# Tile 0 projected in fp32 before it is mixed, column sums from summed weight chunks, two output buffers and eight early mix matrices

## What was changed

The first tile's rows of x, transposed on the host, are put behind each of the four chunks of the weight matrix. TensorE multiplies them with the unsplit fp32 weights in eight matmuls (`first_tile`) that stand between the matmuls of the attention network, in the place of some of the matmuls that keep TensorE busy; the result, v0, is copied to SBUF and multiplied by tile 0's mix matrix. GpSimd adds the four raw weight chunks, and two fp32 matmuls with a matrix of ones give the column sums, in the place of sixteen fp32r matmuls. Tiles 0 to 7 use two pairs of output banks in turn, later tiles three. Mix matrices of eight tiles are laid out early, the other 24 in four portions during tiles 0 to 3. The order of loads changes, and the low parts of the weights are made by other engines and at other places.

```diff
-    EARLY = 4
+    EARLY = 8
...
+    def out_buffer(t):
+        return t % 2 if t < EARLY else (2, 0, 1)[(t - EARLY) % BUFS]
...
             sp.dma_start(cond_sb[:, :], cond).then_inc(cond_in, 16)
+            for c in range(C):
+                w = proj.shape[1] // C
+                sp.dma_start(proj_raw[:, c, :], proj[:, c * w:(c + 1) * w]).then_inc(proj_in[c], 16)
             sp.dma_start(wk_sb[:, :], wk).then_inc(wk_in, 16)
             sp.dma_start(const_sb[:, :], consts).then_inc(const_in, 16)
...
             load(1)
+            load(2)
             sp.dma_start(lb_raw[:, :], lora_b).then_inc(lb_in, 16)
+            load(0)
...
+            pool.wait_ge(proj_lo_done[0], 1)
+            pool.wait_ge(proj_in[0], 16)
+            pool.wait_ge(proj_in[1], 16)
+            nc.gpsimd.tensor_tensor(proj_sum[:, :, :], raw(0), raw(1), ALU.add).then_inc(proj_added, 1)
+            for c in range(2, C):
+                pool.wait_ge(proj_in[c], 16)
+                pool.wait_ge(proj_added, c - 1)
+                nc.gpsimd.tensor_tensor(proj_sum[:, :, :], proj_sum[:, :, :], raw(c),
+                                        ALU.add).then_inc(proj_added if c < C - 1 else proj_sum_done, 1)
+            lo_proj(2)
...
             dve.wait_ge(abias_mm, 1)
             for s in range(SPT):
...
+            lo_proj(1)
+            dve.wait_ge(agg_mm, 1)
+            dve.wait_ge(mixm_zeroed, 1)
+            lay_out_mix(slice(0, EARLY), quadrants).then_inc(mixm_dve, 1)
+            dve.wait_ge(v0_mm, 2)
+            nc.vector.tensor_copy(v0[:, 1, :], ps_out(0)[:, 1, 0:HALF]).then_inc(v0_dve, 1)
...
+            def first_tile(c, h):
+                if h == 0:
+                    pe.wait_ge(proj_in[c], 16)
+                mm = nc.tensor.matmul(ps_out(0)[:, h, 0:HALF], proj_raw[:, c, 2 * HALF:], proj_raw[:, c, h * HALF:(h + 1) * HALF],
+                                      start=(c == 0), stop=(c == C - 1), skip_group_check=True)
...
-            keep_busy(4)
+            keep_busy(2)
+            first_tile(0, 0)
             pe.wait_ge(h0_done, 1)
             nc.tensor.matmul(ps_h1, w1, h0[:, :], start=True, stop=True).then_inc(h1_mm, 1)
-            keep_busy(3)
+            first_tile(0, 1)
             pe.wait_ge(h1_done, 1)
             nc.tensor.matmul(ps_lg, h1[:, :], w2, start=True, stop=True).then_inc(lg_mm, 1)
-            keep_busy(7)
+            for c in range(1, C - 1):
+                for h in range(2):
+                    first_tile(c, h)
             pe.wait_ge(att_done, 1)
             pe.wait_ge(const_in, 16)
             nc.tensor.transpose(ps_attT, att[:, :], ident).then_inc(att_mm, 1)
-            keep_busy(2)
+            first_tile(C - 1, 0)
...
+            first_tile(C - 1, 1)
+            pe.wait_ge(abias_done, SPT)
+            pe.wait_ge(proj_sum_done, 1)
+            for h in range(2):
+                mm = nc.tensor.matmul(ps_csum[:, h, :], ones[:, :], proj_sum[:, h, :], start=True, stop=True)
+            mm.then_inc(csum_mm, 1)
...
+            pe.wait_ge(mixm_act, 1)
+            pe.wait_ge(mixm_dve, 1)
             mix(1)
-            project(0, 3 * C, 6 * C).then_inc(proj_mm, 1)
+            pe.wait_ge(v0_act, 1)
+            pe.wait_ge(v0_dve, 1)
+            for h in range(2):
+                mm = nc.tensor.matmul(ps_out(0)[:, h, 0:HALF], mixm[:, 0, :], v0[:, h, :], start=True, stop=True,
+                                      skip_group_check=True)
+            mm.then_inc(proj_mm, 1)
             mix(2)
```

More of the change, by code:

```diff
@@ L24, in adaln_ffn_program @@
     K = wk.shape[0]
-    HALF = proj.shape[1] // C // 2
+    HALF = (proj.shape[1] // C - P) // 2
     ER = lora_b.shape[0]
@@ L31, in adaln_ffn_program @@
     NG = CH // OG
-    POOL_CHUNKS, DVE_CHUNKS = (0, 2), (1, 3)
-    EARLY = 4
+    EARLY = 8
     LAST = TILES - 1
@@ L36, in adaln_ffn_program, with last_in_buffer @@
     BUFS = 3
+    def out_buffer(t):
+        return t % 2 if t < EARLY else (2, 0, 1)[(t - EARLY) % BUFS]
+    def last_in_buffer(t):
+        return max((u for u in range(t) if out_buffer(u) == out_buffer(t)), default=None)
     ctx = ExitStack()
@@ L49, in adaln_ffn_program @@
         y_lo = sb("y_lo", [P, 2, C, P], F32R)
-        proj_raw = sb("proj_raw", [P, C, 2, HALF])
+        proj_raw = sb("proj_raw", [P, C, 2 * HALF + P])
+        proj_sum = sb("proj_sum", [P, 2, HALF])
+        v0 = sb("v0", [P, 2, HALF])
         proj_hi = sb("proj_hi", [P, C, 2, HALF], F32R)
@@ L56, in adaln_ffn_program @@
         csum = sb("csum", [P, 2, HALF])
-        ones_r = sb("ones_r", [P, P], F32R)
+        ones = sb("ones", [P, P])
         warm_r = sb("warm_r", [P, 2 * P], F32R)
@@ L100, in ps_out @@
         def ps_out(t):
-            b = 2 * (t % BUFS)
+            b = 2 * out_buffer(t)
             return ps_o_all[:, b:b + 2, :]
@@ L105, in ps_gT, with raw @@
             return ps_out(t)[:, 0, HALF:HALF + P]
+        def raw(c):
+            return proj_raw[:, c, 0:2 * HALF].rearrange("p (h n) -> p h n", h=2)
         def route_scratch(bank, first):
@@ L114, in adaln_ffn_program @@
         ps_h0, ps_h1, ps_lg = ps_y_all[:, 0, 0:B], ps_y_all[:, 1, 0:B], ps_y_all[:, 0, 128:128 + K]
-        ps_attT, ps_abias = ps_y_all[0:K, 1, 128:128 + B], ps_o_all[:, 0, 0:B]
-        ps_warm = ps_o_all[:, 1, 0:2 * P]
+        ps_attT, ps_abias = ps_y_all[0:K, 1, 128:128 + B], ps_o_all[:, 3, 384:384 + B]
+        ps_warm = ps_o_all[:, 3, 0:2 * P]
         ps_csum = ps_o_all[:, 2:4, 0:HALF]
@@ L127, in adaln_ffn_program @@
         agg_mm, mixm_zeroed, mixm_act, mixm_dve = (sem(n) for n in ("agg_mm", "mixm_zeroed", "mixm_act", "mixm_dve"))
-        proj_hi_done, csum_mm, csum_done = (sem(n) for n in ("proj_hi_done", "csum_mm", "csum_done"))
+        proj_hi_done, csum_mm = sem("proj_hi_done"), sem("csum_mm")
+        csum_small_done, csum_base_done = sem("csum_small_done"), sem("csum_base_done")
+        proj_added, proj_sum_done = sem("proj_added"), sem("proj_sum_done")
+        v0_mm, v0_act, v0_dve = sem("v0_mm"), sem("v0_act"), sem("v0_dve")
         proj_lo_done = [sem(f"proj_lo_done{c}") for c in range(C)]
@@ L133, in adaln_ffn_program @@
         y_mm, y_hi_done, y_lo_done = sem("y_mm"), sem("y_hi_done"), sem("y_lo_done")
-        y_half_mm, y_half_hi, y_half_lo = (sem(n) for n in ("y_half_mm", "y_half_hi", "y_half_lo"))
         proj_mm, g_done, gT_mm, gT_hi_done, gT_lo_done = (sem(n) for n in ("proj_mm", "g_done", "gT_mm", "gT_hi_done", "gT_lo_done"))
@@ L154, in _ @@
             sp.dma_start(cond_sb[:, :], cond).then_inc(cond_in, 16)
+            for c in range(C):
+                w = proj.shape[1] // C
+                sp.dma_start(proj_raw[:, c, :], proj[:, c * w:(c + 1) * w]).then_inc(proj_in[c], 16)
             sp.dma_start(wk_sb[:, :], wk).then_inc(wk_in, 16)
             sp.dma_start(const_sb[:, :], consts).then_inc(const_in, 16)
[L157 to L161, removed]
             load(1)
+            load(2)
             sp.dma_start(lb_raw[:, :], lora_b).then_inc(lb_in, 16)
+            load(0)
             sp.dma_start(b_base[:, :], b_row.broadcast_to([P, D])).then_inc(b_row_in, 16)
-            for t in range(2, TILES):
+            for t in range(3, TILES):
                 load(t)
@@ L177, in _ @@
             nc.gpsimd.memset(warm[:, :], 0.0).then_inc(warm_set, 1)
-            nc.gpsimd.memset(ones_r[:, :].bitcast(F32), 1.0).then_inc(ones_set, 1)
+            nc.gpsimd.memset(ones[:, :], 1.0).then_inc(ones_set, 1)
             nc.gpsimd.memset(warm_r[:, :].bitcast(F32), 0.0).then_inc(ones_set, 1)
@@ L184, in residual @@
             def residual(t):
-                pool.wait_ge(y_mm, t + 1)
+                if t == 0:
+                    pool.wait_ge(x_in[0], 16)
+                else:
+                    pool.wait_ge(y_mm, t)
                 pool.wait_ge(ab_row_done, t + 1)
@@ L191, in residual, with lo_proj @@
                 nc.gpsimd.tensor_tensor(xs[:, t, :], xs[:, t, :], b_base[:, :], ALU.add).then_inc(x_sum_done, 1)
-            for c in POOL_CHUNKS:
+            def lo_proj(c):
                 pool.wait_ge(proj_hi_done, c + 1)
-                nc.gpsimd.tensor_tensor(proj_lo[:, c, :, :], proj_raw[:, c, :, :],
-                                        proj_hi[:, c, :, :].bitcast(F32), ALU.subtract).then_inc(proj_lo_done[c], 1)
+                nc.gpsimd.tensor_tensor(proj_lo[:, c, :, :], raw(c), proj_hi[:, c, :, :].bitcast(F32),
+                                        ALU.subtract).then_inc(proj_lo_done[c], 1)
+            pool.wait_ge(proj_lo_done[0], 1)
[8 more added lines that the diff above has]
+            lo_proj(2)
             pool.wait_ge(abias_done, SPT)
-            pool.wait_ge(csum_done, 1)
+            pool.wait_ge(csum_small_done, 1)
             pool.wait_ge(cond_in, 16)
@@ L207, in _ @@
                                     ALU.add).then_inc(zb_done, 1)
-            pool.wait_ge(lb_hi_done, 1)
```

(95 more changed lines are left out.)

## The program it belongs to

```python
h = gelu(embedding @ W0 + b0); h = gelu(h @ W1 + b1)        # exact gelu, embedding is cond_128
att = softmax(h @ W2 + b2)                                  # one row of 8 weights per sample
agg_w = einsum('bk,koi->boi', att, weight)                  # one 32x32 mix matrix per sample
agg_b = att @ bias_k
c = einsum('boi,bih->boh', agg_w, x) + agg_b[:, :, None]    # x is 128 samples x 32 x 512
base = c @ W_base.T + b_base
weights = sparsemax(c @ W_router.T + b_router)              # 8 experts
out = x + base + einsum('bser,bse,ero->bso', c @ lora_A, weights, lora_B)
```

## Where the time went without the edit

| | |
|---|---|
| median of three runs | 193.85 us (192.22 to 193.89) |
| the profiled execution | 192.38 us, span 190.6 us |
| busy share of the span | TensorE 96%, VectorE 56%, GpSimd 49%, ScalarE 32% |
| chain that ended last, TensorE's share | 91% |
| mean granted TensorE clock | 0.988 of full speed |

### Profiler output for the unedited kernel

The page is one execution under the profiler, slowest core; times in us unless marked ns, Lnnn a source line. Parts: engine busy times, 40 slices in busy tenths (PEclk is TensorE's granted clock), DMA queues, the critical chain, the costliest instruction groups (busy, mean ns, idle before and its releaser), DMA issues.

```text
span 190.6 us, 3478 instructions
## 1 busy us (share of the span) xinstructions
PE 183.0 (96%) x1325; PEld 180.8 (95%) x1325; DVE 105.8 (56%) x382; ACT 60.4 (32%) x126; POOL 92.7 (49%) x80
## 2 busy tenths in 40 slices
PE   6799979999999999999999999999999999999993
PEld 6689879999999999999999999999999999999992
DVE  0387865566555555556655655555566565555573
ACT  3855913333223322333322332233332233223320
POOL 8253734444555554354455555444445555544453
PEclk9978999999999999999999999999999999999998
DMA  5999997111111101111111110111111111011113
GB/s 158 339 328 394 384 387 283 63 55 55 55 58 55 50 15 48 57 55 60 55 55 55 58 52 14 47 55 55 55 58 57 55 56 57 17 39 58 55 55 110
DMA packets 10543, 19.15 MB, mean 100 GB/s; under 512 B 1176, under 2 KB 1688, under 8 KB 10528
## 3 DMA queue, kind: packets, MB, share of 16 engines
q1 hardware_dynamic: 10528, 18.95, 27.6%
HBM read 10.56 MB, written 8.39 MB: 99 GB/s over the span
## 4 chain that ended last, share of the span: by engine, by line
PE 91%; DVE 3%; ACT 2%; DMA 1%; POOLq 1%; POOL 1%; issue 1%; DVEq 0%
PE ps_o L440 57%; PE ps_y L428 15%; PE ps_o L451 11%; PE ps_o L446 2%; PE ps_o L467 2%; DMA cond_sb<-cond_dram 1%; DVE mixm L304 1%; PE ps_o L423 1%; POOLq L39 1%; PE ps_y L508 1%; POOL xs L188 1%; ACT L251 1%; PE ps_o L516 1%; PE ps_o L403 0%; PE ps_y L408 0%
## 5 line engine op out<-in xcount | busy, mean ns | idle before, releaser
L188 POOL TENSOR_TENSOR xs<-xs,ab_row 128x512 f32<-128x512 f32 x32 | 41.2, 1288 | 80.7 <-ACT ab_row L228 80.7
L440 PE MATMUL ps_o<-proj_hi,y_hi 128*128 128x324 f32 x248 | 62.2, 332 | 0.0
L440 PE MATMUL ps_o<-proj_hi,y_lo 128*128 128x324 f32 x248 | 57.0, 312 | 0.0
L440 PE MATMUL ps_o<-proj_lo,y_hi 128*128 128x324 f32 x248 | 57.0, 311 | 0.0
L379 DVE TENSOR_TENSOR xs<-ps_o,xs 128x512 f32<-128x512 f32 x31 | 21.4, 691 | 41.6 <-PE ps_o L451 41.6
L191 POOL TENSOR_TENSOR xs<-xs,b_base 128x512 f32<-128x512 f32 x32 | 40.8, 1275 | 4.6
L217 ACT CAST y_hi<-ps_y 128x512 fp32r<-128x512 f32 x31 | 18.2, 588 | 74.1 <-PE ps_y L428 74.1
L440 PEld LDWEIGHTS ps_o<-proj_hi,y_lo 128*128 128x128 f32 x248 | 41.6, 188 | 0.0
L440 PEld LDWEIGHTS ps_o<-proj_lo,y_hi 128*128 128x128 f32 x248 | 41.0, 188 | 0.0
L440 PEld LDWEIGHTS ps_o<-proj_hi,y_hi 128*128 128x128 f32 x248 | 39.7, 190 | 0.2
L428 PE MATMUL ps_y<-mixm,xs 128*128 128x128 f32 x256 | 34.7, 279 | 0.1
(11 more groups left out here) (89 smaller groups left out, 145.0 us busy)
## 6 DMA issues: line engine op xcount, KB each, us to landing
xs<-x_in_dram SPq DMA_DIRECT2D x32, 256.0 KB, 9.4
out_dram<-xs SPq DMA_DIRECT2D x31, 256.0 KB, 2.0
proj_raw<-proj_dram SPq DMA_DIRECT2D x4, 324.0 KB, 4.7
lb_raw<-lora_b_dram SPq DMA_DIRECT2D x1, 256.0 KB, 5.9
b_base<-b_row_dram SPq DMA_DIRECT2D x1, 256.0 KB, 7.5
out_dram<-xs SPq DMA_DIRECT2D x2, 128.0 KB, 1.8
cond_sb<-cond_dram SPq DMA_DIRECT2D x1, 205.0 KB, 2.8
const_sb<-consts_dram SPq DMA_DIRECT2D x1, 68.0 KB, 2.3
```

What stands on the lines that cost most here:

```text
L188: nc.gpsimd.tensor_tensor(xs[:, t, :], xs[:, t, :], ab_row[:, t % 2, :], ALU.add).then_inc(x_ab_done, 1)
L440: mm = nc.tensor.matmul(ps_out(t)[:, h, 0:HALF], a[:, t % 2, c, :], b[:, c, h, :], start=(m < 2), stop=(m >= 6 * C - 2), skip_group_check= ...
```

## Timing with the edit

Run time went down by 3.0%.

The changed kernel took 187.57 us (median of four runs, 186.42 to 188.50) beside 193.03 us for the kernel before: ratio 0.9702, 95% interval 0.965 to 0.9755. In a second comparison it took 188.86 us beside 192.32 us, ratio 0.9799 (0.9767 to 0.9831). So it is faster by 2 to 3%, and the two comparisons, of one program, differ by about a per cent. The ratios are of fast runs, which leaves out two of the ten runs of the kernel with the late layouts put back, and they are not the quotients of the medians beside them (0.972 and 0.982 here).

What follows compares the result with a forecast made beforehand. TensorE was taken to bound the kernel, without pause from tile 2's projection at 28.90 us; 10.5 us removed less 5.8 added (1.5, 3.2, 1.1) gave a 4.7 us gain, forecast 189.2 us, range 187.2 to 191.8.

Steps and rivals of the forecast that it cites:

- The gain is the shift of tile 2's projection start: TensorE never pauses from 28.90 us on, so the change is worth how much earlier tile 2's projection starts: net 4.7 us.
- Removed: 3.3 us of column sums, 3.6 of tile 0's pieces, 2.0 of its mix, and a stand of 1.64 before its transpose: Before tile 2's projection, sixteen column-sum matmuls, 24 projection pieces, a half-clock mix and a TensorE stand go: 10.5 us together.
- Fp32 matmuls and their waits for weight chunks push the attention matmuls by 1.5 us: Fp32 matmuls that fit no gap, with in-order chunk waits, move the attention matmuls from 8.89 to about 10.4: plus 1.5 us.
- 3.2 us between the attention matmuls and tile 1's mix, for VectorE's layouts and GpSimd's adding: Before tile 1's mix, VectorE's copies, low parts and doubled layouts, and GpSimd's adds at about 1.84 a chunk: plus 3.2 us.
- An fp32 matmul of 324 columns takes 0.56, tile 0's two mixing matmuls 1.1: On TensorE before tile 2's projection: twelve fp32 matmuls at 0.56 us, 6.8 in all; tile 0's two mixing matmuls add 1.1.
- The two output buffers do not bind: Two output buffers should cost no wait, since finishing a tile ends before the next mix does; no size given.
- The strongest way to not faster: half clock and late chunks: TensorE's fp32 stretch at lower clock, blocked on late chunks: 6.8 us more, 196.0 us; chances 0.09 within 1%, 0.04 slower.

Runs made afterwards that it cites:

- the first four kernels: Kernel before with new layouts alone, 192.03 us, or plus column sums, 191.30; changed kernel with late layouts put back, 193.33, or sixteen column-sum matmuls put back, 188.00.

## Review

### Why the prediction was right, and where its steps missed

The forecast was 189.2 us (187.2 to 191.8); measured were 187.57 us beside 193.03, and 188.86 us beside 192.32 in a second comparison. The main cause is that tile 2's projection, from which on TensorE works without a pause at 5.3 us a tile, starts earlier: at 25.28 us instead of 28.90 in the profiled executions, whose spans differ by 3.9 us. Two parts of the change are needed for it together. With the late mix matrices laid out again ahead of tile 0's routing, the kernel took 193.33 us beside 193.80 for the kernel before, ratio 0.998, so nothing was left; with the new placing of the layouts alone on the kernel before, it took 192.03 us, ratio 0.989; and all of the change but tile 0's fp32 projection gave 191.30 us, also 0.989. Placing and fp32 projection together, with the old sixteen column-sum matmuls, gave 188.00 us, ratio 0.972.

Below, the first profile is the profiled execution of the changed kernel at 188.50 us, the second the one of the same program taken again, at 189.69 us.

- *The gain is the shift of tile 2's projection start.* Right: 3.6 of the 3.9 us.
- *Removed: 3.3 us of column sums, 3.6 of tile 0's pieces, 2.0 of its mix, and a stand of 1.64 before its transpose.* Right to 0.1 us as a subtraction from the kernel before (the two lots of eight column sums took 1.67 and 1.49, so 3.2), and the stand is indeed gone. But the 2.04 us of the mix were its price at half clock; at full clock a mix takes 0.89, so 1.1 us of the term were the clock's, and the half-clock stretch did not go: it fell on other work. And 1.64 is too small as the worth of moving the layouts once tile 0 comes earlier: with the layouts put back, TensorE stood 3.50 us and then ran at half clock, 1.5 us more, and the spans of the two differ by 4.9 us. A part of those 3.50 us comes from how they were put back, eight portions in a row (4.08 us) where the kernel before had five (2.92).
- *Fp32 matmuls and their waits for weight chunks push the attention matmuls by 1.5 us.* Mis-sized in the first profile: they began at 11.41 instead of 8.89, 2.5 us later; in the second they began at 10.39, the forecast 1.5. In the first TensorE waited 0.9 us for loads ahead of them, 0.6 for weight chunks and 0.3 for the identity, in the second for none. Putting the small constants' loads ahead of the chunks made the first fp32 matmul wait until 5.97 us and moved the attention transpose to 12.34; the kernel took 189.37 us beside 188.86.
- *3.2 us between the attention matmuls and tile 1's mix, for VectorE's layouts and GpSimd's adding.* Right in size: 3.5 us in the first profile (13.61 to 17.12) and 3.2 in the second (12.60 to 15.76). In the second VectorE's layouts were what held it, as forecast: they ended at 15.66, the mix began at 15.76; with the late layouts put back it was 16.44 and 16.53, with the constants first 17.48 and 17.58. In the first profile they ended at 15.92, and TensorE was busy until 17.12 with a last fp32 projection (1.38) and the column sums (2.14), mostly at half clock. GpSimd's adding did not bind there: it took 1.6 a chunk, not 1.84, and was done at 12.91.
- *An fp32 matmul of 324 columns takes 0.56, tile 0's two mixing matmuls 1.1.* Right: 0.55 at 10.86 us, and 1.09. The Trainium skill, FP8 and Floating Point Precision, section TensorE Precision Notes, says that true fp32 makes four passes through the array; the trace agrees roughly, 0.55 beside 0.149 for an fp32r piece of the same size.
- *The two output buffers do not bind.* Right: from 22 to 70 us the first profile has no wait of TensorE.
- *The strongest way to not faster: half clock and late chunks.* Both came in the first profile, and cost a part of the gain: the last fp32 projection and the column sums took 3.5 us, and 1.8 us at full clock in the kernel with the constants first. Of these 1.7 us some 1.1 were lost, an estimate: the mix could not have begun before VectorE's layouts ended at 15.92. In the second profile the half clock fell on the three mixes behind the sums, which took 5.5 us in place of 2.9.

The sum of the forecast was a gain of 4.7 us, 10.5 removed less 5.8 added. In the profiled pair the same terms measure 10.4 and 7.1 (2.5, 3.5 and 1.1), and shorter pieces, such as the transpose, another 0.3, which makes the 3.6. So the term that missed is the start of the attention matmuls, by 1.0 us. The spans differ by 3.9, the medians by 5.5 and 3.5: the error of the sum is no larger than what differs from one comparison to the next, and that 189.2 lies so near the two medians is in part luck.

What the column sums bring is open. With the sixteen matmuls put back the kernel took 188.00 us, ratio 0.972, between the 0.970 and 0.980 of the change; the sums themselves took 3.68 us in place of 2.14, but that execution waited for no load and began its attention matmuls 1.4 us earlier than the first profile. What the order of loads and the two output buffers bring was not measured apart.

### What to carry to other kernels

Removing work from a busy engine pays only up to the next wait: before a prologue is shortened, look for what other engines still do in front of the first use, and move it behind. With the late layouts put back in one piece, TensorE stood 3.50 us where it had stood 1.64 before the change. Where matmuls that only keep TensorE busy are replaced by useful ones in an in-order queue, each can become a wait for its data, ahead of the critical chain (0.6 us in one execution, none in another, and 1.1 where the weight chunks were loaded behind the constants). The last load that the chain of waits names need not be what binds: the identity landed at 10.46 us, 0.2 us after TensorE's own queue had run out (7.84 + 2.45 = 10.29), and moving it ahead, at the price of later weight chunks, gained nothing.

### What the runs showed of the hardware that was not expected

In the kernel with the late layouts put back, after TensorE had stood 3.50 us, the granted clock went from 1.00 to 0.50, that is from 2.4 to 1.2 GHz, some 0.3 us before 26.00 by the mean of 0.85 over 24.90 to 26.00, and came back between 28 and 30 us. The Trainium skill, TensorE: Matmul & The Clock Gate, section "Part 1: The HAM clock gate", says that activity releases a throttled clock and idle time brings the throttle back; this stand agrees. But the clock also fell where TensorE had been busy. In the profile of the change taken a second time (stretch, length, busy and count, granted clock, DMA share, GB/s):

```profile
12.00:13.40 1.40, 1.40 (x9) 1.00 1.06 404
13.40:15.70 2.30, 1.56 (x4) 0.58 1.05 403
15.70:20.00 4.30, 4.24 (x14) 0.50 1.06 388
```

In the kernel with the constants first, which had waited 1.1 us for its first chunk, the granted clock reads 1.00 for the whole span. So in these runs idle time alone does not tell where the half-clock stretch falls, and it moved between executions of the same program: 13 to 17 us in one, 13 to 20 in the other.

The granted clock also reads 1.00 at the very start, where the matmuls say otherwise: the pair of fp32 records at 4.58 us took 1.42, the same pair at 9.85 took 0.55; with the constants first a pair at 7.89 took 1.08 and one at 12.44 took 0.55. In the first microseconds the durations, not the clock's column, tell the speed. Nor does the mean granted clock rank whole executions: of the 19 runs of the kernel before that stand beside the first four kernels, the four with a mean of 1.000 are the slowest (194.4 to 194.6 us). No trace of those four was kept, so why is open.

VectorE's making of a low part (128x648) took 0.83 us beside an idle GpSimd, but from 1.66 to 2.13 in six executions (the kernel before, the change again and four of the others) in which GpSimd was at work on a tensor of that size when it began, and it ended 0.7 us after GpSimd's instruction each time. In the change taken again:

```profile
11.15 1.55 POOL L211 TENSOR_TENSOR proj_lo<-proj_raw,proj_hi 128x648 fp32r<-128x648 f32 x1
...
11.72 1.68 DVE L315 TENSOR_TENSOR proj_lo<-proj_raw,proj_hi 128x648 fp32r<-128x648 f32 x1
```

In the first profile of the change VectorE's began as GpSimd's adding ended and took 0.88, and GpSimd's next took 2.14 in place of 1.55. It looks as if one waits for the other; no run was made to test that. VectorE's early layouts stand behind this instruction in the changed kernel, and tile 1's mix behind them, so if that is so, GpSimd's work delays the start where TensorE's waits name VectorE.
